# Last q rows in five loads, x tiles loaded in the last conv stage, and denominators, kv fold and first variance in another order

## The chip, the cores and the metric

The kernel runs on one core of one Trainium2 chip. The metric is the device time of one execution in microseconds (us); lower is better. Three executions of the kernel before took 5954.09, 5971.23 and 5973.67 us, and their median is 5971.23 us.

The core has a matrix engine (TensorE, in the rows PE, with its weight loads as PEld), a vector engine (VectorE, DVE), a scalar engine (ScalarE, ACT), a general one (GpSimd, POOL) and a queue that issues transfers (SyncE, SP). Each works through its own instructions in the order in which they are written, and they wait for each other on semaphores. Transfers between HBM and the on-chip memory (SBUF) are DMAs; matrix products land in PSUM banks.

## The reference

The input x has 8 images of 256 channels and 64 by 64 positions. Each image goes through a linear attention with a skip connection, and its 4096 positions then go as tokens through a switch-like mixture of 8 experts with a capacity of 5120 slots, again with a skip connection:

```python
x = x + _L0_conv_ref(_ln_c(x), ...)        # layer norm over channels, then:
#   qkv = conv2d(x, w_qkv)                                # 1x1
#   agg = conv2d(conv2d(qkv, w_dw, 5x5 depthwise), w_pw)  # second set of q, k, v
#   q, k = relu(q), relu(k); v gets a row of ones
#   vk  = einsum('bgdn,bgen->bgde', v, k)
#   out = einsum('bgde,bgen->bgdn', vk, q)
#   out = out[:, :, :DIM] / (out[:, :, DIM:] + EPS)       # the last row is the denominator
#   out = conv2d(out, w_proj), batch norm
t = t + _L0_ffn_ref(_ln_t(t), ...)         # gate, top expert, relu MLP, gather back
```

The denominator of a position needs the sums over k (kernel name `dn`) and all q channels of that position. q has two sets of 256 channels: one straight from the 1x1 convolution, one from the 5x5 convolution (agg).

## The kernel before, in words

The work before the experts is done image by image, with a loop body for images 2 to 7 and unrolled copies for the first and last. An image has six chunks of 128 channels in the order k, v, k, v, q, q (`CHUNKS`, line 24). For each chunk t the 1x1 products are laid out as a grid, spilled to HBM and read back regrouped (`conv_in`), and `conv` (PE, line 727) makes the 5x5 and the grouped 1x1 convolution of 16 groups in eight pairs p = 0 to 7. A pair's product lies in one of two PSUM banks V0 and V1, and ACT (even pairs, line 888) or DVE (odd pairs, line 1058) takes it out with a relu into one of two halves of the tile `qe`.

For the two q chunks the pairs leave the core: `q_away` (SP, line 468) writes each pair's 256 KB from `qe` to `q_rows` in HBM, and `q_back` (SP, line 475) reads rows back in a layout that has all 16 channels of a pair on 16 partitions. A read may only be issued when the writes of its last two pairs have landed, and SP waits for that in its queue. Chunk 4 comes back as one load of 128 rows into `q0`; chunk 5 comes back into `xn` in three loads of 64, 32 and 32 rows. Behind them SP loads the first tiles of two later uses of x: `load_x` (line 418, the next image's x for its layer norm) and `load_x2` (line 426, this image's x for the skip connection).

After the last convolution come:

- `fold`: the products of k and v (`vkt`) times the projection weights. `fold(0)` (PE, line 758) stands before the last chunk's convolution, `fold(1)` (PE, line 764; ACT takes its result out at line 964 into `att_w`) between the two halves of it.
- `den(r)`: denominators. `dens` (PE, line 784) multiplies `dn` with four tiles of q (c = 0 to 3: `q0`, `xn`, `q0`, `xn` in the rows) for two steps at once, each c into its own 32 rows of a V bank; c = 3 is the one that needs chunk 5 back from HBM. ACT takes the bank out (line 955), and `recip` (DVE, lines 1153 to 1157) makes the reciprocal. r = 0 lies in V0, r = 1 in V1.
- `with_bias(0)` (ACT, line 970): the skip connection's x plus a bias. ACT has it ahead of its first `den`.
- eight steps s with `attend(s)` (PE line 793 spreads the reciprocals, DVE line 1162 multiplies q by them), `proj(s-1)` (PE line 803), and in between the next image's layer norm: `add_halves` (POOL, line 561, needs the x tile), `mu` (PE line 645, then DVE line 1077), `square` (ACT line 898), `var` (PE line 653, then ACT line 905), `inverse` (DVE line 1082) and `norm`. The x tile of the next step is only loaded when DVE is done with `mu`.

The function `image` writes this order once for all engines; each engine leaves out what is not its own. The convolution's weights come from POOL (line 572), are split by ACT (line 929, high part) and DVE (line 1126, low part), and the inputs likewise (ACT line 933, DVE line 1130); PE waits for DVE's parts pair by pair.

Of the kernel before, what the change touches and what calls it, by code (L numbers as in the profile page):

```python
# [9 lines left out]
NT = NTOK // TILE  # L10
# [8 lines left out]
NCHUNK = 6  # L19
# [87 lines left out]
def image(ph, more):  # L107
# [3 lines left out]
    for t in range(NCHUNK):  # L111
# [4 lines left out]
        ph["conv"](t, 0)  # L116
        if t + 1 == NCHUNK:
            ph["fold"](1)
        if 0 < t < FIRST_Q - 1:
# [5 lines left out]
        if CHUNKS[t][0] == "v":  # L125
            ph["flush"](t)
            if t + 1 == FIRST_Q:
                ph["qkv"](t + 1)
            ph["vka"](CHUNKS[t][1])
            if t + 1 == FIRST_Q:  # L130
                ph["prep"](t + 1)
            else:
                ph["tr"](t + 1)
    ph["out"]()
    ph["den"](0)
    for half in range(2):
        ph["recip"](0, half)
    for s in range(NT + 3):
        if s % 2 == 0 and s + 2 < NT:
            ph["den"](s // 2 + 1)  # L140
        if s < NT:
            ph["attend"](s)
        if more and 1 <= s <= NT:
            ph["inverse"](s - 1)
# [8 lines left out]
        if 1 <= s <= NT:  # L153
            ph["proj"](s - 1)
        if more and s < NT:
            ph["var"](s)
# [41 lines left out]
def mixer_and_dispatch(nc, keep, D):  # L198
# [8 lines left out]
    with ExitStack() as ctx:  # L207
# [192 lines left out]
        def _(sp):  # L400
# [20 lines left out]
            def one_image(b, fills, more):  # L421
# [49 lines left out]
                def q_back(h, first, last):  # L471

                    for p in (last - 1, last):
                        hold(sp, qe_out[p % 2], (b * 8 + 4 * h + p // 2) * 16 + 32)
                    sp.dma_start(qr[2 + h][16 * first:16 * last + 16, :], D["q_rows"][h, 16 * first:16 * last + 16, :])\
                        .then_inc(q_in[h], 16)
# [22 lines left out]
                for p in range(NPAIR):  # L499
                    q_away(NCHUNK - 1, p)  # L500
                    if p == 0:
                        q_back(0, 0, NPAIR - 1)
                    if p == 4:
                        q_back(1, 0, 3)
                    if p == 6:
                        q_back(1, 4, 5)
                q_back(1, 6, 7)
                if more:
                    load_x(b, 0)
                load_x2(0)  # L510
                for s in range(NT + 1):
# [96 lines left out]
        def _(pe):  # L608
# [69 lines left out]
            def one_image(b, more):  # L678
# [96 lines left out]
                def dens(r):  # L775
                    if r >= 2:
                        pe.wait_ge(den_out, b * (NT // 2) + r - 1)
                    else:
                        pe.wait_ge(v_out[r], b * 24 + 25)
                    for par in range(2):  # L780
                        for c in range(4):
                            if r == 0 and par == 0 and c >= 2:
                                pe.wait_ge(q_in[c - 2], (b * (1, 3)[c - 2] + (1, 3)[c - 2]) * 16)
                            last = mm(Vb[r % 2][32 * c:32 * c + 32, :], dn[:, c, 16 - 16 * par:48 - 16 * par],
# [993 lines left out]
```

## Time and profile before

| | |
|---|---|
| median of three executions | 5971.23 us |
| profiled execution | 5976.05 us |
| its span | 5974.2 us |
| PE busy | 5320.7 us (89% of the span) |
| weight loads busy | 4397.5 us (74%) |
| DVE busy | 3529.0 us (59%) |
| ACT busy | 2846.7 us (48%) |
| POOL busy | 2429.5 us (41%) |

The busy times are sums over the whole span, which has stages with different limits; the change touches one stretch of each image, where the last convolution ends and the attention begins. The fourth image has it at about 1884 to 1945 us from the span's start, and the rows further below are taken from there. In the rows of a timeline the first number is the start in us, the second how long it took, and a bracket tells how long the engine had been idle and what ended that. A transfer's row is the time at which SP issued it, and the time to its landing stands in another view.

### The profile page before, as it was taken

The numbers are of one execution on the slowest core, as the hardware profiler recorded it, in microseconds if no ns is written. First come the engines' busy times: TensorE is split into PE (matmuls) and PEld (weight loads), VectorE is DVE, ScalarE is ACT, GpSimd is POOL, SyncE is SP. The second block draws the span as 40 slices with busy tenths as digits, with TensorE's granted clock in tenths as the row PEclk, the third lists the DMA queues.
The fourth block names the chain that finished last, engine by engine and source line by source line (L and its number), as shares of the span: only waits on it lengthen the run. The fifth ranks groups of instructions, "written<-read, shape, count | busy, mean of one in ns | idle before, by whom it ended". The sixth has DMA issues, their size and how long they took to land. (4 is left out here: it accounts for less than half of the span.)

```text
span 5974.2 us, 98072 instructions
## 1 busy us (share of the span) xinstructions
PE 5320.7 (89%) x32868; PEld 4397.5 (74%) x32868; DVE 3529.0 (59%) x5720; ACT 2846.7 (48%) x4642; POOL 2429.5 (41%) x1947
## 2 busy tenths in 40 slices
PE   6988898998998999889899899879999999999975
PEld 4766676776676777667677677668888888888864
DVE  4456556556655755655665575556666666666642
ACT  2334343433433434333444343337666666776642
POOL 2332442433433334143343343334555556555540
PEclk9999999999999999999999999989999999999986
DMA  5863334324424423332432442434444444444339
GB/s 170 243 196 108 125 108 126 122 82 147 145 77 138 140 83 130 115 129 90 133 119 75 150 136 81 131 99 135 159 144 154 159 153 159 158 152 134 112 99 405
DMA packets 514858, 824.21 MB, mean 138 GB/s; under 512 B 53197, under 2 KB 375318, under 8 KB 512400
## 3 DMA queue, kind: packets, MB, share of 16 engines
q1 hardware_dynamic: 457360, 698.98, 36.2%
q0 software_dynamic: 39680, 86.67, 4.4%
q10 hardware_dynamic: 17408, 33.56, 1.5%
q8 instruction: 201, 3.29, 0.2%
q14 instruction: 209, 1.71, 0.1%
HBM read 510.92 MB, written 331.11 MB: 141 GB/s over the span
## 5 line engine op out<-in xcount | busy, mean ns | idle before, releaser
L572 POOL TENSOR_TENSOR toep<-dwt,pwt 128x512 f32<-128x512 f32 x512 | 687.4, 1349 | 982.3 <-PE V L727 952.2
L1437 PE MATMUL H<-rowt,w 128*128 128x512 f32 x3408 | 838.4, 403 | 59.3 <-ACT hid L1506 51.6
L1449 PE MATMUL Y<-w,hid 128*128 128x256 f32 x6816 | 820.0, 280 | 0.0
L1437 PEld LDWEIGHTS H<-rowt,w 128*128 128x128 f32 x3408 | 644.9, 192 | 230.2 <-ACT hid L1506 72.3
L1449 PEld LDWEIGHTS Y<-w,hid 128*128 128x128 f32 x6816 | 807.5, 188 | 0.1
L672 PE MATMUL G<-xn,wq 128*128 128x512 f32 x1536 | 687.0, 603 | 32.3 <-DVE grid L1093 14.3
L727 PE MATMUL V<-conv_hi_a,toep_hi_a 128*128 128x256 f32 x2048 | 623.1, 304 | 87.1 <-issue 87.1
L727 PE MATMUL V<-conv_in,toep_hi_a 128*128 128x256 f32 x2048 | 597.5, 292 | 0.0
L672 PEld LDWEIGHTS G<-xn,wq 128*128 128x128 f32 x1536 | 288.7, 193 | 384.4 <-issue 330.8
L727 PEld LDWEIGHTS V<-conv_hi_a,toep_hi_a 128*128 128x128 f32 x2048 | 397.3, 194 | 118.7 <-issue 118.1
L1396 POOL TENSOR_TENSOR res<-res,val 128x1024 f32<-128x1024 f32 x71 | 301.8, 4251 | 374.0 <-DVE val L1542 372.4
L1569 DVE TENSOR_TENSOR hid<-act_out,hid 128x512 fp32r<-128x512 f32 x568 | 371.1, 689 | 131.7 <-ACT hid L1506 131.4
L1399 POOL DMA_INDIRECT y<-res,pick x284 | 377.0, 1327 | 137.0 <-issue 73.6
L1505 ACT ACTIVATE act_out<-H,b 128x512 f32<-128x512 f32 x568 | 407.3, 717 | 50.8 <-PE H L1437 34.8
L1407 POOL DMA_INDIRECT res<-y,pick x284 | 319.8, 1126 | 239.4 <-DMA y<-res,pick 172.7
L1506 ACT ACTIVATE hid<-H,b 128x512 fp32r<-128x512 f32 x568 | 409.6, 721 | 0.0
L727 PEld LDWEIGHTS V<-conv_in,toep_hi_a 128*128 128x128 f32 x2048 | 397.8, 194 | 5.7 <-issue 5.7
L727 PE MATMUL V<-conv_hi_a,toep_lo 128*128 128x256 f32 x1344 | 390.5, 291 | 0.0
L1533 DVE TENSOR_TENSOR w<-w2s,w 128x2048 fp32r<-128x2048 f32 x71 | 171.7, 2418 | 342.3 <-ACT w L1479 342.3
L1479 ACT ACTIVATE w<-w2s 128x2048 fp32r<-128x2048 f32 x71 | 135.9, 1914 | 485.5 <-DMA b<-in_b 485.5
L727 PE MATMUL V<-conv_hi_b,toep_hi_b 128*128 128x256 f32 x1024 | 305.4, 298 | 63.5 <-DVE toep_lo L1126 37.6
L1093 DVE COPY grid<-G 128x512 f32<-128x512 f32 x192 | 132.1, 691 | 361.6 <-PE G L672 361.6
(205 smaller groups left out, 11478.4 us busy)
## 6 DMA issues: line engine op xcount, KB each, us to landing
spill<-grid SPq DMA_DIRECT2D x192, 578.0 KB, 2.8
conv_in<-spill SPq DMA_DIRECT2D x384, 289.0 KB, 4.2
w1s<-in_w SPq DMA_DIRECT2D x71, 1024.0 KB
w2s<-in_w SPq DMA_DIRECT2D x71, 1024.0 KB, 5.9
xt<-in_x SPq DMA_DIRECT2D x128, 512.0 KB, 3.9
slots<-q SPq DMA_DIRECT2D x81, 536.0 KB, 10.0
rows<-slots SPq DMA_DIRECT2D x71, 536.0 KB, 3.6
q_rows<-qe SPq DMA_DIRECT2D x128, 256.0 KB, 2.5
```

The costliest lines, as they stand in the source:

```text
L572: nc.gpsimd.tensor_tensor(matrices(n // 2)[0][:, n % 2, :, :].rearrange("p q (c s) -> p q c s", c=8), dwt[:, t_ % 2, g, :].rearrange("p (q ...
L672: last = mm(o[:, :], wq[:, k, t_, :], xn[:, k, w * TILE:(w + 1) * TILE], start=k == 0, stop=k == 1)
L727: last = mm(o[:, at:at + 256], w[:, n % 2, q, :], v[:, g, y:y + NB, x:x + NB], start=q + hw + hx == 0, stop=q + hw == 4)
L1396: nc.gpsimd.tensor_tensor(res[par][:, :, :], res[par][:, :, :], val[par][:, :, :], ALU.add).then_inc(added, 1)
L1399: nc.gpsimd.indirect_dma_start(out=D["y1"], out_offset=bass.IndirectOffsetOnAxis(ap=pick[(four + 2) % 4][:, j:j + 1], axis=0), in_=res[par ...
L1407: nc.gpsimd.indirect_dma_start(out=res[par][:, j, :], out_offset=None, in_=D["y1"], in_offset=bass.IndirectOffsetOnAxis(ap=pick[four][:, j ...
L1437: last = mm(Hb[f % 4][:, :], w1[par][hw][:, k, 128 * f:128 * f + 128], rowt[par][hx][:, k, :], start=k + hw + hx == 0, stop=k + hw == 2)
L1449: last = mm(Yb[i][:, 256 * (j % 2):256 * (j % 2) + 256], hid[par][hh][:, f, 128 * j:128 * j + 128], w2[par][hw][:, f, :], start=f + hh + h ...
L1505: A(act_out[:, f % 4, :], Hb[f % 4][:, :], ACT.Relu, bias=b1[par][:, f:f + 1])
L1506: A(hid[par][0][:, f, :], Hb[f % 4][:, :], ACT.Relu, bias=b1[par][:, f:f + 1]).then_inc(h_out[f % 4], 1)
L1533: V.tensor_tensor(w[1][:, :, :], src[:, :, :], w[0][:, :, :], ALU.subtract).then_inc((w1_lo, w2_lo)[layer], 1)
L1569: V.tensor_tensor(hid[par][1][:, f, :], act_out[:, f % 4, :], hid[par][0][:, f, :], ALU.subtract)\
```

## The change

Five things change, on three engines' queues.

The rows of chunk 5 come back in five loads instead of three: 32, 32, 32, 16 and 16 rows, for pairs 0 and 1, 2 and 3, 4 and 5, then 6, then 7. The semaphore count for c = 3 goes from three loads to five. The first x tiles are loaded behind the write of pair 1 instead of behind the last q load. The `fold(1)` products leave the middle of the convolution and stand behind the first denominators. Those denominators take c = 0, 1 and 2 for both steps first and c = 3 for both behind them. `den(0)` stands ahead of `out`, which on ACT is `with_bias(0)`. And the first `var` stands one step later, behind the second `attend`.

```diff
         ph["conv"](t, 0)
-        if t + 1 == NCHUNK:
-            ph["fold"](1)
...
+    ph["den"](0)
+    ph["fold"](1)
     ph["out"]()
-    ph["den"](0)
...
             ph["attend"](s)
+        if more and s == 1:
+            ph["var"](0)
...
-        if more and s < NT:
+        if more and 1 <= s < NT:
             ph["var"](s)
...
-                    for p in (last - 1, last):
+                    for p in range(max(first, last - 1), last + 1):
                         hold(sp, qe_out[p % 2], (b * 8 + 4 * h + p // 2) * 16 + 32)
...
-                    if p == 4:
-                        q_back(1, 0, 3)
-                    if p == 6:
-                        q_back(1, 4, 5)
-                q_back(1, 6, 7)
-                if more:
-                    load_x(b, 0)
-                load_x2(0)
+                    if p == 1:
+                        if more:
+                            load_x(b, 0)
+                        load_x2(0)
+                    if p in (2, 4, 6):
+                        q_back(1, p - 2, p - 1)
+                q_back(1, 6, 6)
+                q_back(1, 7, 7)
...
-                    for par in range(2):
-                        for c in range(4):
+                    there, late_ = ((0, 1, 2), (3,)) if r == 0 else ((0, 1, 2, 3), ())
+                    for par, c in [(i, c) for cs in (there, late_) for i in range(2) for c in cs]:
                             if r == 0 and par == 0 and c >= 2:
-                                pe.wait_ge(q_in[c - 2], (b * (1, 3)[c - 2] + (1, 3)[c - 2]) * 16)
+                                pe.wait_ge(q_in[c - 2], (b * (1, 5)[c - 2] + (1, 5)[c - 2]) * 16)
```

SP's queue at the end of the last chunk in the first image, before, from the load of chunk 4 on (`q_rows<-qe` is a write of a pair, `xn<-q_rows` a load back, `xt0` the next image's x, `xt1` this one's):

```order
L475 DMA q0<-q_rows 128x4096
L468 DMA q_rows<-qe 128x2x256 x4
L475 DMA xn<-q_rows 64x4096
L468 DMA q_rows<-qe 128x2x256 x2
L475 DMA xn<-q_rows 32x4096
L468 DMA q_rows<-qe 128x2x256
L475 DMA xn<-q_rows 32x4096
L418 DMA xt0<-in_x 128x2x512
L426 DMA xt1<-in_x 128x2x512
```

The same place now (all lines are one higher):

```order
L476 DMA q0<-q_rows 128x4096
L469 DMA q_rows<-qe 128x2x256
L419 DMA xt0<-in_x 128x2x512
L427 DMA xt1<-in_x 128x2x512
L469 DMA q_rows<-qe 128x2x256
L476 DMA xn<-q_rows 32x4096
L469 DMA q_rows<-qe 128x2x256 x2
L476 DMA xn<-q_rows 32x4096
L469 DMA q_rows<-qe 128x2x256 x2
L476 DMA xn<-q_rows 32x4096
L469 DMA q_rows<-qe 128x2x256
L476 DMA xn<-q_rows 16x4096 x2
```

Both x loads (512 KB each) moved ahead of six pair writes and of all loads of chunk 5, and the last load is half as large with its twin right ahead of it.

PE's queue from the end of the convolution to the second denominators, before (an ISA or REGISTER_ALU row is a wait; V0 is r = 0, V1 is r = 1):

```order
L727 MATMUL V1<-conv_hi_b,toep_lo 128x256
...
L784 MATMUL V0<-q0,dn 32x512
L784 MATMUL V0<-xn,dn 32x512
L783 ISA
L784 MATMUL V0<-q0,dn 32x512
L783 ISA
L784 MATMUL V0<-xn,dn 32x512
...
L784 MATMUL V1<-q0,dn 32x512
```

The same place now, where the wait for chunk 5 is the REGISTER_ALU of line 784:

```order
L785 MATMUL V0<-xn,dn 32x512
L784 ISA
L785 MATMUL V0<-q0,dn 32x512 x2
L785 MATMUL V0<-xn,dn 32x512
L785 MATMUL V0<-q0,dn 32x512
L784 REGISTER_ALU
L785 MATMUL V0<-xn,dn 32x512 x2
L765 MATMUL T0<-wp,vkt 128x264
L765 MATMUL T1<-wp,vkt 128x264
L617 REGISTER_ALU
...
L785 MATMUL V1<-q0,dn 32x512
```

Six of the eight V0 products now stand ahead of the wait for chunk 5 instead of three, and the four products of `fold(1)` stand between V0 and V1.

ACT's queue behind its last convolution pair, before:

```order
L888 ACTIVATE qe<-V0 128x512
L967 REGISTER_ALU
L970 ACTIVATE xb<-xt1,bias 128x16x16 x4
L952 ISA
L955 ACTIVATE kt<-V0,eps 128x512
L952 REGISTER_ALU
L955 ACTIVATE kt<-V1,eps 128x512
```

The same queue now, from the first denominators on:

```order
L956 ACTIVATE kt<-V0,eps 128x512
L357 REGISTER_ALU
L965 ACTIVATE att_w<-T0 128x264
L965 ACTIVATE att_w<-T1 128x264
L357 REGISTER_ALU
L965 ACTIVATE att_w<-T0 128x264
L965 ACTIVATE att_w<-T1 128x264
L968 REGISTER_ALU
L971 ACTIVATE xb<-xt1,bias 128x16x16 x4
L953 REGISTER_ALU
L956 ACTIVATE kt<-V1,eps 128x512
```

The bias work moved from ahead of the first denominators to behind them, with the four `att_w` copies in between.

## Rows read from the trace of the kernel before

**Rows 1.** Waits, whole run: engine and line, releaser: us in total, times, longest

```profile
PE V L784 <- DMA xn<-q_rows: 71.5, 8, 9.7
...
ACT qe L888 <- DMA q_rows<-qe: 13.7, 1, 13.7
```

**Rows 2.** Timeline of SP, fourth image: start, length of issue, transfer

```profile
1887.35 12.11 SPq L468 DMA_DIRECT2D q_rows<-qe  x4
...
1908.10 0.34 SPq L475 DMA_DIRECT2D xn<-q_rows  x1
1909.57 0.37 SPq L468 DMA_DIRECT2D q_rows<-qe  x1
1913.57 0.32 SPq L475 DMA_DIRECT2D xn<-q_rows  x1
```

**Rows 3.** Timeline of PE, fourth image: start, length, line, product, idle before

```profile
1893.04 2.25 PE L764 MATMUL T<-wp,vkt 128*128 128x264 f32 x8
1894.92 0.48 PE L727 MATMUL V<-conv_hi_b,toep_hi_b 128*128 128x256 f32 x1
...
1918.33 1.06 PE L784 MATMUL V<-xn,dn 128*32 128x512 f32 x1 [9.04 <-DMA xn<-q_rows]
...
1920.90 1.06 PE L784 MATMUL V<-xn,dn 128*32 128x512 f32 x1
...
1928.71 3.78 PE L793 MATMUL G<-rec_a,zeros_and_ones 128*128 128x512 f32 x8 [4.06 <-DVE rec_a L1157]
...
1942.00 1.13 PE L645 MATMUL G<-dwt,mean_w 128*128 128x512 f32 x2 [0.23 <-POOL dwt L561]
...
1955.22 2.25 PE L793 MATMUL G<-rec_b,zeros_and_ones 128*128 128x512 f32 x8
1957.42 1.10 PE L645 MATMUL G<-dwt,mean_w 128*128 128x512 f32 x2
```

**Rows 4.** Timeline of ACT, fourth image

```profile
1898.42 0.60 ACT L888 ACTIVATE qe<-V 128x512 f32<-128x512 f32 x1 [1.76 <-PE V L727]
...
1920.79 2.70 ACT L970 ACTIVATE xb<-xt,bias 128x256 f32<-128x256 f32 x4 [14.74 <-DMA xt<-in_x]
1923.40 0.67 ACT L955 ACTIVATE kt<-V,eps 128x512 f32<-128x512 f32 x1
```

**Rows 5.** Timeline of DVE, fourth image

```profile
1892.45 1.81 DVE L1126 TENSOR_TENSOR toep_lo<-toep,toep_hi_b 128x1024 fp32r<-128x1024 f32 x1 [0.19 <-ACT toep_hi_b L929]
...
1900.57 1.22 DVE L1126 TENSOR_TENSOR toep_lo_b<-ktf,toep_hi_b 128x1024 fp32r<-128x1024 f32 x1
...
1936.33 1.74 DVE L1153 RECIPROCAL kt<-kt 128x256 f32<-128x256 f32 x1
```

**Rows 6.** DMA issues, 1880 to 1930: transfer, count, KB each, us to landing

```profile
q_rows<-qe SPq DMA_DIRECT2D x9, 256.0 KB, 2.5
q<-q_rows SPq DMA_DIRECT2D x1, 2048.0 KB, 8.1
xn<-q_rows SPq DMA_DIRECT2D x1, 1024.0 KB, 8.0
xn<-q_rows SPq DMA_DIRECT2D x2, 512.0 KB, 4.6
```

**Rows 7.** DMA issues, 1909 to 1910: the write of the last pair alone

```profile
q_rows<-qe SPq DMA_DIRECT2D x1, 256.0 KB, 3.9
```

**Rows 8.** Windows: stretch, busy time of each engine, PE clock, DMA share, GB/s

```profile
1904.00:1906.00 2.00, 2.00 (x18) 2.00 (x17) 0.00 (x0) 0.55 (x1) 0.00 (x0) 1.00 0.80 163
...
1914.00:1916.00 2.00, 0.00 (x0) 0.00 (x0) 0.00 (x0) 0.00 (x0) 0.00 (x0) 0.50 1.03 254
...
1924.00:1926.00 2.00, 0.65 (x2) 0.00 (x0) 1.90 (x2) 0.76 (x2) 0.00 (x0) 1.00 0.00 0
```

**Rows 9.** Timeline of POOL, fourth image

```profile
1891.84 1.34 POOL L572 TENSOR_TENSOR ktf<-dwt,pwt 128x512 f32<-128x512 f32 x1 [0.46 <-PE V L727]
...
1896.93 2.93 POOL L572 TENSOR_TENSOR toep<-dwt,pwt 128x512 f32<-128x512 f32 x2 [1.74 <-PE V L727]
...
1940.65 1.30 POOL L561 TENSOR_TENSOR dwt<-xt 128x512 f32<-128x512 f32 x1 [19.79 <-DMA xt<-in_x]
```

## The prediction

> **What bounds the kernel now.** Read first the waits of the whole run: PE waits for the loads of q rows eight times, once in each image, 71.5 us in all and at most 9.7 [rows 1]. So each image has a hole of about 9 us in the busiest engine, and the change is aimed at it. Then follow the fourth image's hole through the timelines; the other images show the same chain within some tenths of a us. The last convolution pair is written to HBM at 1909.57, and only when that write has landed is the last read issued, at 1913.57 [rows 2]. The write took 3.9 us [rows 7], the read 4.6 [rows 6], and PE goes on at 1918.33 after 9.04 us of nothing [rows 3]. Behind it the hole has an echo. V0 is complete at 1920.90 + 1.06 = 1921.96 [rows 3], but ACT takes it out only at 1923.40, since the bias work of 2.70 us, itself waiting for an x tile, stands ahead on its queue [rows 4]. From there the reciprocal takes 1928.71 - 1923.40 = 5.3 us, in which PE idles 4.06 [rows 3]. And the granted clock, last, has gone: it is at 0.50 (1.2 GHz) in 1914 to 1916 after the long idle, at 1.00 (2.4 GHz) in 1924 to 1926 after six us of work [rows 8], and after the second idle the first eight spreading products take 3.78 us where the same eight later take 2.25 [rows 3].
>
> **The change part by part**, per image, in the fourth one.
>
> *The fold leaves the convolution.* Its products start at 1893.04 and the convolution goes on at 1894.92 [rows 3]. Without them PE waits there for DVE's low weights, ready at 1892.45 + 1.81 = 1894.26 [rows 5]. So at most 0.66 goes; with a semaphore's way from DVE to PE I take 0.4. Everything up to the last pair's write comes that much sooner.
>
> *The last write.* Its 3.9 us are long because a 512 KB read was issued 1.5 us ahead of it (1908.10 against 1909.57) [rows 2, 7]; the median of the nine writes around is 2.5 [rows 6]. Now the read of pairs 4 and 5 can go about 2 us sooner, as the piece that held up the write of pair 5 is 512 KB and no longer 1024, and the last write has a nearly empty queue ahead. I take 2.5: a gain of 1.4, with 0 as the lower end.
>
> *The last read, of 16 rows for 32.* No row shows 16. By bytes it would lie below 4.6 by half the step from 1024 to 512 KB (8.0 - 4.6) [rows 6]: 2.9, a gain of 1.7. But 2048 KB in 128 rows took 8.1, no more than 1024 KB in 64 rows [rows 6], so rows on fewer partitions are dearer per byte. I take the nearest row, 4.6, a gain of 0. Below nothing is possible too: its twin is issued just ahead, and if the last read waits for half of it, that costs 2.3. 
>
> *The bias behind the denominators, x tiles early.* ACT now takes V0 out as it is complete: 1923.40 - 1921.96 = 1.4 us [rows 3, 4]. The late c = 3 products alone still take the same four passes behind the load, so nothing more comes from the earlier six.
>
> Up to the first spreading product that is 0.4 + 1.4 + 0 + 1.4 = 3.2 us.
>
> *The fold's new place.* It is hidden while DVE makes the reciprocal: 5.3 us of cover. At full clock it takes 1.9 (1893.04 to 1894.92) [rows 3], its last two copies on ACT some 0.8 (from 0.60 for a copy of 512 columns [rows 4]), and the V1 products half of what V0's took at half clock (1918.33 to 1921.96), 1.8: 4.5 in all, so it costs nothing. At half clock it is 3.8 + 0.8 + 3.6 = 8.2, and 2.9 stick out.
>
> *The clock.* PE idles some 2 us less and then works on through c = 3, fold and V1 with no second hole. From restart to spreading there are about 9 us of nearly unbroken work, more than the six after which the clock was back [rows 8]. So I expect the spreading at full clock, 3.78 - 2.25 = 1.5 us, and the `mu` product behind it at 1.10 [rows 3] where half clock gives some 1.8: 2.2 together; 0 if the clock stays low.
>
> *The first `var` one step on.* It no longer blocks the second spreading, but what stands behind is the second `mu`, and that starts at 1942.00, released by POOL [rows 3], whose addition at 1940.65 waited for a tile [rows 9] that is loaded only after DVE's first `mu` ended at 1936.33 [rows 5]. That chain stays as long, so I count 0.
>
> *POOL's first addition* (1.30 [rows 9]) now runs right behind its last weights, which end at 1896.93 + 2.93 = 1899.86 [rows 9], beside DVE's split at 1900.57, on which PE waits. Such a split takes 1.22 with POOL still and 1.81 with POOL in the row at 1891.84 [rows 5, 9]: between 0 and 1.3 (a whole addition), and I take 0.5 lost. The Trainium skill (SBUF — State Buffer, "SBUF: two separate sides") says that GpSimd and a VectorE operation with two SBUF inputs lock each other out for a whole instruction; the 0.6 more at 1892.45 agrees. By it the full 1.3 could be lost in each image, and the sum would be 6 us less.
>
> *The x loads in the queue* (1 MiB ahead of the write of pair 2) cost 0: that write is issued about 1891.3 (second of the four in 1887.35 to 1899.46 [rows 2]) and needed by ACT at 1898.42 [rows 4], 7.1 us on. 2.5 for itself and 4.0 for 1 MiB at the rate of the 2 MiB load [rows 6] make 6.5. That cover is thin; it is a rival.
>
> Sum: 3.2 + 2.2 - 0.5 = 4.9 us in seven images; the last has no next image's work and keeps 3.2 and about half of the clock's, 4.3: 39 us. The profiled execution took 5976.05 us (span 5974.2), so 5937; it lies 5 above the median of the runs, 5971.23, so I forecast 5932. All upper ends give 0.66 + 1.4 + 1.7 + 1.4 + 2.2 = 7.4 an image, 59 us, 5912; all lower ones (0 + 0 - 2.3 + 1.4 - 2.9 - 1.3) a loss of 5.1, 41 us, 6012.
>
> **The rivals.**
> 1. *The clock stays low and fold and V1 become the path.* For it: behind the load c = 3 works alone on a quarter of the columns, and the clock may not count that as work. Against: the fold uses the whole array. Then 3.2 - 2.9 + 0 - 0.5 = -0.2 an image: 5971 or 5973, no change.
> 2. *The pieces stand in each other's way*: write and twin leave the last landing where it was, so the change doesn't do what its first part says. For it: both reads of 16 rows and the write are out at once, and a write took 3.9 us with one read ahead [rows 7]. Then 0.4 + 1.4 + 2.2 - 0.5 = 3.5 an image, 28 us: 5943.
> 3. *Slower: the writes of chunk 5 land late behind the x loads.* ACT's relu of pair 4 waits for the write of pair 2, DVE's of pair 5 for that of pair 3, which has a 512 KB read ahead as well; both stand before splits on which PE waits. For it: ACT once waited 13.7 us for such a write [rows 1], and the queue moved only 163 GB/s with the reads back in it [rows 8], at which 1 MiB takes 6.4 us. Then the first write is 2.5 + 6.4 - 7.1 = 1.8 late, and the second by that, by 4.6 for the read and more. From 4.9 us an image it eats the gain; with 8, between that and 13.7, the kernel is 8 x 3.1 = 25 slower: 5996. Against: PE's and DMA's times above give a margin of 0.6.
>
> **How the numbers follow.** Forecast 0.60, rival 1 0.17, rival 2 0.14, rival 3 0.09. What can be told from no change is 0.3%, 18 us. The forecast and rival 2 are faster, save some 0.05 with small gains; rival 1 is no change, with a little on the slower side. So faster 0.69, same 0.21, slower 0.10. The range for 8 in 10 takes the forecast, rival 2 and the better part of rival 1: 5911 (all upper ends) to 5966.
>
> **What would show it.** Right: PE's wait for q rows down from 9.04 to about 6 to 7, the last write landing in 2.5, the last read near 4.5, no ACT wait between V0 and its copy, clock at 1.00 in the spreading, and the second `mu` still released by POOL. Wrong: a wait of ACT's or DVE's relu for `q_rows` in each image (rival 3), the spreading released by V1 rather than by the reciprocal (rival 1), a last read well over 4.6 from its issue (rival 2). The last read at 2.9 would put the time near 5918.

## The result, and the profile after

The changed kernel took 5941.88 us (median of ten executions, 5924.07 to 5954.66) beside 5967.02 for the kernel before on the same chip: a ratio of 0.9953, 95% interval 0.9937 to 0.9968, some 28 us less. The same kernel, measured again among the experiments, gave 0.9972 (0.9956 to 0.9989). The two intervals meet between 0.9956 and 0.9968, 19 to 26 us less. So it is faster, by about 0.3 to 0.5%, where 39 us of the profiled 5976, 0.65%, were forecast.

The profiled execution of the changed kernel took 5941.9 us, its span 5940.1. The two lines of the waits that answer to [rows 1] (engine and line, releaser: us in total, times, longest):

```profile
PE V L785 <- DMA xn<-q_rows: 52.5, 8, 6.9
...
ACT qe L889 <- DMA q_rows<-qe: 25.5, 4, 13.8
```

PE's hole is 19 us smaller in all, 6.5 instead of 9.0 us in the fourth image. ACT's long wait (13.7 us before, 13.8 after) stands in both kernels ahead of the first image's chunk 4, outside the changed stretch. New are three waits of 3.8 to 4.0 us, in the first, fourth and fifth image, behind the x loads as rival 3 had it; in the other images up to the seventh ACT idles 3.6 us at that place for PE's product.

The fourth image's SP queue after (start, length of issue, transfer), with the landing times of the transfers between 1866 and 1900 below it (transfer, count, KB each, median us to landing):

```profile
1870.22 0.39 SPq L419 DMA_DIRECT2D xt<-in_x  x1
1870.80 0.39 SPq L427 DMA_DIRECT2D xt<-in_x  x1
1873.30 0.37 SPq L469 DMA_DIRECT2D q_rows<-qe  x1
...
1892.08 0.36 SPq L469 DMA_DIRECT2D q_rows<-qe  x1
1892.63 2.95 SPq L476 DMA_DIRECT2D xn<-q_rows  x2
```

```profile
xn<-q_rows SPq DMA_DIRECT2D x3, 512.0 KB, 4.6
xt<-in_x SPq DMA_DIRECT2D x2, 512.0 KB, 7.3
xn<-q_rows SPq DMA_DIRECT2D x2, 256.0 KB, 3.9
```

The write of the last pair, alone, around 1892:

```profile
q_rows<-qe SPq DMA_DIRECT2D x1, 256.0 KB, 3.1
```

PE from there on (start, length, line, product, idle before), to set beside [rows 3]:

```profile
1884.53 0.39 PE L728 MATMUL V<-conv_hi_b,toep_hi_b 128*128 128x256 f32 x1 [1.43 <-DVE toep_lo_b L1127]
...
1899.18 3.62 PE L785 MATMUL V<-xn,dn 128*32 128x512 f32 x4 [6.53 <-DMA xn<-q_rows]
1902.73 2.81 PE L765 MATMUL T<-wp,vkt 128*128 128x264 f32 x8
...
1908.17 2.25 PE L794 MATMUL G<-rec_a,zeros_and_ones 128*128 128x512 f32 x8 [0.18 <-DVE rec_a L1158]
...
1913.85 0.73 PE L794 MATMUL G<-rec_a,zeros_and_ones 128*128 128x512 f32 x2 [1.45 <-DVE xn L1078]
1916.05 0.74 PE L794 MATMUL G<-rec_a,zeros_and_ones 128*128 128x512 f32 x2 [1.47 <-DVE kt L1163]
...
1919.06 1.12 PE L646 MATMUL G<-dwt,mean_w 128*128 128x512 f32 x2 [1.70 <-POOL dwt L562]
```

ACT there, beside [rows 4]: the copy of V0 waits for PE's products alone, and the bias stands behind the four `att_w` copies:

```profile
1902.84 0.69 ACT L956 ACTIVATE kt<-V,eps 128x512 f32<-128x512 f32 x1 [14.29 <-PE V L785]
...
1905.86 2.80 ACT L971 ACTIVATE xb<-xt,bias 128x256 f32<-128x256 f32 x4
```

To set runs beside each other, places are told from here on as the time since the load of chunk 4 was issued, as a mean over images 2 to 7 (in the fourth that load is at 1884.00 before, 1866.29 after). "Third spreading" is the first product that needs the second reciprocals, the last place that the change could reach directly.

| us behind the load of chunk 4 | last write | PE resumes | ACT takes V0 | spreading | second mu | third spreading |
|---|---|---|---|---|---|---|
| before | 25.6 | 34.3 | 39.4 | 44.7 | 57.9 | 71.2 |
| after | 25.8 | 33.0 | 36.7 | 42.0 | 52.9 | 67.6 |

So 5.0 us are won up to the second mu, of which 1.4 are gone again at the third spreading. From one chunk-4 load to the next an image takes 487.4 us before and 484.2 after (means of seven), 3.3 less. Seven times that and 4.7 in the last image and the experts make 27.6 of the 34.1 us between the two spans. The other 6.5 lie ahead of the first image's chunk 4, where nothing was changed, and are not the change's. From the third spreading to the next load of chunk 4, where nothing was changed, an image takes 416.2 us before and 416.5 after, so the whole gain is made ahead of that place. In the second execution of the changed kernel that was profiled the same stretch takes 414.3: one execution differs from the next by some 2 us an image where no instruction differs.

### The profile page after: what moved, and what is told of

Read it like the earlier page. It is cut to its first block and busy times, and to the rows that moved or that the text cites. A ratio compares the mean times of both kernels' runs of the same rounds, so it can differ in the third digit from the quotient of the medians.

```text
span 5940.1 us, 98104 instructions
## 1 busy us (share of the span) xinstructions
PE 5316.7 (90%) x32868; PEld 4381.5 (74%) x32868; DVE 3534.8 (60%) x5720; ACT 2847.4 (48%) x4642; POOL 2420.4 (41%) x1947
```

## The experiments

All are edits of the changed kernel, and each ratio is to the kernel before on the same chip, with its 95% interval. The first four ran together, so did the next four, and the last four, on three chips. Only the last four have the changed kernel beside them; between chips the ratios alone can be set beside each other, and most of their intervals overlap.

**The fold back inside the convolution.** Nothing else differs.

```diff
-    ph["fold"](1)
     ph["out"]()
...
         ph["conv"](t, 0)
+        if t + 1 == NCHUNK:
+            ph["fold"](1)
```

> The changed kernel, with the four kv products and their copies in the middle of the last convolution again. Theory (the move is worth the 0.4 us by which PE goes on sooner, 10.52 against 10.92 us behind the load of chunk 4, and its new place is hidden by the reciprocal): PE goes on at 10.9, the last write is issued some 0.2 to 0.4 later, the spreading still waits for the reciprocal and starts 0.2 to 0.4 later, 2 to 3 us in all: 5944. Rival (the products keep the clock up behind the load): without them PE idles 3 us between the V1 products and the spreading, the clock falls, the spreading takes 3.8 instead of 2.25 and the second mu comes 2 us later: 16 us, 5958.

Ratio 0.9980 (0.9966 to 0.9994). The last write comes at 26.5, 0.7 later than in the changed kernel, the second mu at 54.9 (2.0 later), the third spreading at 70.5 (2.9 later). In the fourth image's PE timeline:

```profile
1926.16 2.02 PE L786 MATMUL V<-xn,dn 128*32 128x512 f32 x4
1931.73 2.73 PE L795 MATMUL G<-rec_a,zeros_and_ones 128*128 128x512 f32 x8 [3.55 <-DVE rec_a L1159]
1934.26 1.91 PE L647 MATMUL G<-dwt,mean_w 128*128 128x512 f32 x2
```

Without the fold behind it PE again idles 3.55 us ahead of the spreading, the eight products take 2.73 us for 2.25, and the mu product 1.91 for 1.10. In all seven images the clock in the 2 us behind the spreading's start is at 0.50 to 0.88, in the changed kernel at 1.00. So the rival came out: the fold's new place is worth more than the 0.4 us of the convolution, and the filled second hole is what keeps the clock. Of the 0.7 at the last write 0.4 are the fold's own (in the fourth image PE goes on 10.92 us behind the load of chunk 4, in the changed kernel 10.52). For the rest, POOL's addition comes later with the fold back and falls beside DVE's larger split, of the weights, which takes 2.12 us where it takes 1.21 in the changed kernel:

```profile
1904.75 1.79 POOL L563 TENSOR_TENSOR dwt<-xt 128x512 f32<-128x512 f32 x1
1905.51 2.12 DVE L1128 TENSOR_TENSOR toep_lo_b<-ktf,toep_hi_b 128x1024 fp32r<-128x1024 f32 x1
```

**x tiles late again**, everything else as changed.

```diff
-                    if p == 1:
-                        if more:
-                            load_x(b, 0)
-                        load_x2(0)
...
                 q_back(1, 7, 7)
+                if more:
+                    load_x(b, 0)
+                load_x2(0)
```

> The changed kernel, with the first two x loads behind the last q load again, where they were before. Theory (the early x loads cost something in the convolution and bring nothing, as the bias no longer stands ahead of the denominators): the write of pair 2, which took 7.3 us with x ahead of it, lands in about 3.5, ACT's relu of pair 4 no longer waits for it, POOL's first addition no longer stands beside DVE's last splits, so the last pair's write comes about 25.1 us after the load of chunk 4 was issued instead of 25.8, and everything behind it 0.6 sooner: 8 x 0.6 = 5 us less than the changed kernel's 5942, some 5937. The bias work then waits for x until about 6 us behind the last load's issue, which is still ahead of the place where ACT reaches it. Rival (early x is what frees ACT and the layer norm): ACT's bias or the first mu waits for x again, the spreading starts later than 41.9 us behind the load of chunk 4, and the kernel is 1 to 2 us an image slower, 5950 to 5958.

Ratio 0.9948 (0.9927 to 0.9969). The last write comes at 25.1, 0.7 sooner, PE resumes 0.5 sooner and the spreading is 0.5 sooner. So the early loads cost 0.7 us at the last write and 0.5 at the spreading, and bring nothing, since the bias no longer stands ahead of the denominators. What they cost is seen ahead of pair 6. DVE's split with the early loads (first fence, the changed kernel, with POOL's addition of the x halves beside it) and with the late ones (second fence, this run):

```profile
1881.25 1.29 POOL L562 TENSOR_TENSOR dwt<-xt 128x512 f32<-128x512 f32 x1
1881.81 1.36 DVE L1131 TENSOR_TENSOR conv_in<-conv_in,conv_hi_b 128x578 fp32r<-128x578 f32 x1 [2.56 <-ACT conv_hi_b L934]
```

```profile
1904.67 0.76 DVE L1130 TENSOR_TENSOR conv_in<-conv_in,conv_hi_b 128x578 fp32r<-128x578 f32 x1 [2.18 <-ACT conv_hi_b L933]
...
1907.08 0.39 PE L727 MATMUL V<-conv_hi_b,toep_hi_b 128*128 128x256 f32 x1 [0.72 <-DVE toep_lo_b L1126]
```

The split took 1.36 instead of 0.76 beside POOL, and PE waited 1.43 instead of 0.72 for its successor. At the third spreading nothing is left of the 0.5 (68.1 against 67.6): in this run the clock fell in the second spreading of every image. In the second profile of the changed kernel, where it fell in every image too, the third spreading is at 68.4.

**Three loads again instead of five.**

```diff
-                    if p in (2, 4, 6):
-                        q_back(1, p - 2, p - 1)
-                q_back(1, 6, 6)
-                q_back(1, 7, 7)
+                    if p == 4:
+                        q_back(1, 0, 3)
+                    if p == 6:
+                        q_back(1, 4, 5)
+                q_back(1, 6, 7)
```

> The changed kernel, with chunk 5 read back in the three loads of before (64, 32 and 32 rows), x still early. Theory (the pieces are what shortened the wait): the last write lands in about 3.9 instead of 3.1, the last load in 4.6 instead of 3.9, PE's wait is 1.5 longer (8.0 for 6.5), and all behind it 1.5 later: 8 x 1.5 = 12 us, 5954. Rival (the pieces only share the same queue, and the wait went down as the denominators for c = 0 to 2 were put ahead): wait and times within 0.4 of the changed kernel's, 5942 to 5945.

Ratio 0.9954 (0.9941 to 0.9968). The last write stays at 25.8, PE resumes at 33.7, 0.7 later (0.5 later than in the second profile of the changed kernel), and the second mu is 0.85 later. So the pieces are worth 0.5 to 0.7 us at the restart. Eight times that, 4 to 6 us, is too little for the interval, and the ratio is that of the changed kernel.

**The bias ahead of the first denominators again**, on ACT alone, with x early.

```diff
-                image(dict(ln, qkv=qkv, tr=tr, prep=prep, out=lambda: with_bias(0), vka=nothing, fold=fold, den=dens,
+                image(dict(ln, qkv=qkv, tr=tr, prep=prep, out=nothing, vka=nothing, fold=fold, den=lambda r: (with_bias(0) if r == 0 else None, dens(r)),
```

> The changed kernel, with ACT's bias work ahead of its first denominators again, x still early. Theory (with x early the bias work runs while PE waits for the q rows and delays nothing, so either of the two edits would do): ACT does the 2.7 us behind its last relu, takes V0 out when it is complete, the spreading starts at 41.9 us behind the load of chunk 4 as in the changed kernel: 5942, no change. Rival (the place of the bias is what frees 1.4 us): the spreading starts 1.4 later, 8 x 1.4 = 11 us, 5953.

Ratio 0.9955 (0.9938 to 0.9971). The bias now runs at 22, while PE still convolves, and V0 is taken out at 37.0, the spreading starts at 42.4, 0.4 later than changed, of which PE's restart (33.4 for 33.0) already has all. From the restart to ACT's copy it is 3.6 us here, with the early x alone, and 3.7 in the run with x late, with the later bias alone, for 5.1 before. So either edit removes the 1.4 us by itself.

**The first var back in its place.**

```diff
-        if more and s == 1:
-            ph["var"](0)
...
-        if more and 1 <= s < NT:
+        if more and s < NT:
             ph["var"](s)
```

> The changed kernel, with the first var where it was before, ahead of the second spreading. Theory (the second mu is held by the tile that is loaded only after the first mu, so var's place is worth nothing): PE waits some 3.4 us for the squares ahead of var, the second spreading comes later, but the second mu stays at 52.8 to 53.2 us behind the load of chunk 4 and the third spreading within 0.5 of the changed kernel's mean of 67.6; the whole within 4 us of it. Rival (var's move is worth the wait that it removes): the second mu comes 1.5 to 2 us later, 12 to 14 us in seven images.

Ratio 0.9962 (0.9941 to 0.9983). The second mu is at 53.1 for 52.9: the move was worth nothing there, as forecast. The PE rows say why:

```profile
1932.67 0.65 PE L652 MATMUL T<-toep,mean_w 128*32 128x128 f32 x16 [3.53 <-ACT toep L897]
1933.24 3.50 PE L792 MATMUL G<-rec_a,zeros_and_ones 128*128 128x512 f32 x8
1936.87 1.18 PE L644 MATMUL G<-dwt,mean_w 128*128 128x512 f32 x2
```

PE idles 3.53 us once, where the changed kernel idles 1.45, 1.47 and 1.70 in three places (its PE rows above), and both reach the second mu at the same time. Behind it the order of before is better: the third spreading is at 66.6, 1.0 and 1.8 us sooner than in the two profiles of the changed kernel. From the second mu to there it is 13.3 us before, 13.5 with var back, but 14.7 and 15.2 in the changed kernel. So var's move is what gives back the 1.4 us. The total time does not show it: the ratio's interval takes in the changed kernel's.

**The second mu behind the first projection.** In the changed kernel PE waits for POOL at that mu with the projection ready behind it.

```diff
                         if more and j == 0:
                             ln["norm"](s)
+                            if s == 0:
+                                ln["mu"](1)
...
-                image(dict(ln, norm=nothing, qkv=qkv, tr=tr, prep=nothing, conv=conv, flush=lambda t_: turn_conv(t_, 7), vka=vka, fold=fold, out=out,
+                image(dict(ln, norm=nothing, mu=lambda u: ln["mu"](u) if u != 1 else None, qkv=qkv, tr=tr, prep=nothing, conv=conv, flush=lambda t_: turn_conv(t_, 7), vka=vka, fold=fold, out=out,
```

> The changed kernel, with PE's second mu behind the first quarter of the first projection instead of ahead of it. Theory (what the second mu gains is given back ahead of the third spreading, since PE waits 1.7 us for POOL's addition there, and in five of seven images the granted clock falls in that thin stretch and makes var, mu and the projection's first quarter slow): the projection starts at about 51 instead of 53.7 to 55, the clock stays at 1.00 in more images, and the third spreading starts at 65.0 to 66.0 instead of 67.6 on average: 12 to 18 us less than the changed kernel, a ratio to the kernel before of about 0.993. Rival (the third spreading is held by DVE's second reciprocal, not by PE): it stays at 67.6, no change.

Ratio 0.9938 (0.9910 to 0.9966). The projection starts at 51.8 instead of 54.5, the second mu at 56.0 instead of 52.9, and the third spreading at 65.9 instead of 67.6, 1.65 sooner. The interval of the ratio still takes in the changed kernel's 0.9953. So it was the projection that the late x tile held up, through the mu ahead of it.

**PE kept busy in the hole.** Twenty products whose result nobody reads stand ahead of those with c = 3.

```diff
+                            if r == 0 and par == 0 and c == 3:
+                                pe.wait_ge(k_out, b * 5 + 6)
+                                for _ in range(20):
+                                    mm(Kb[:, :], spread[:, 0, :], zeros_and_ones[:, 0:4, :], start=True, stop=True)
```

> The changed kernel, with twenty more products of 512 columns on PE ahead of the wait for chunk 5, into a bank that nobody reads; they fill about 5.5 of the 6.5 us of waiting. Theory (the low clock behind the wait costs 1.8 us in the c = 3 products, which stand on the path): the clock stays at 1.00 through the wait, the four late passes take 1.8 instead of 3.6, ACT takes V0 at 34.9 instead of 36.6 us behind the load of chunk 4, the spreading starts at about 40.1 instead of 41.9: 8 x 1.8 = 14 us less than the changed kernel, a ratio of about 0.993. Rival (the clock falls whatever stands there, or these products run over and hold up c = 3): the spreading at 41.9 or later, the time unchanged or some us more.

Ratio 0.9933 (0.9906 to 0.9960). The wait left behind them is 2.1 to 3.1 us in images 1 to 7; c = 3 takes 1.90 us at full clock in all images but one (3.35 in the fourth, where the clock had fallen), and the spreading comes at 41.2, 0.8 sooner. That it is not more is PE's restart, 0.65 later: the last write lands in 3.7 us instead of 3.0. In the four runs with products in this hole it takes 3.2 to 3.9 us on average, but in the run with the bias first 3.3 too, so whether the products cause it is open. At the third spreading nothing is left of it (67.6), since the clock then falls in the second spreading.

**x late, mu behind the projection and the twenty products together** (the three edits above).

> The changed kernel with three edits: x loads behind the last q load, the second mu behind the projection's first quarter, and the twenty filling products. If the three theories hold side by side: 0.3 for x, 1.8 for the clock behind the wait and 1.8 for the second mu, 3.9 us an image, some 30 us less than the changed kernel, a ratio of 0.990. Rival (they share one gain, as a later clock fall takes back what an earlier start gives): no better than the best of the single edits, 0.993.

Ratio 0.9920 (0.9895 to 0.9944). The parts do not add: PE restarts at 33.35, 0.85 later than with x late alone, as the last write takes 3.9 us; behind a wait of 2.7 to 3.1 us the clock has fallen in images 1 to 7 (c = 3 takes 3.3 to 3.6 us), and the spreading is at 42.2, no sooner than in the changed kernel. The third spreading is at 66.3. The ratio is the lowest of all here, but the changed kernel did not run beside it.

The next four were to settle where the 1.4 us between the second mu and the third spreading go, and beside them the changed kernel ran once more.

> The changed kernel itself, as the measure for the three beside it on the same chip: a ratio of 0.9953 within 0.0015, as in the first measurement, the third spreading at +66 in images whose clock is kept and at +68 to +69 in the others. If its ratio comes out well away from that, the chip or the runs count for more than the differences between these kernels.

Ratio 0.9972 (0.9956 to 0.9989), spreading 42.1, second mu 53.2, third spreading 68.4; the profiled execution took 5940.16 us where the median of twelve is 5957.12. In this execution the clock fell in the second spreading in all seven images; in the first one it had held in the second and fourth. Windows of the fourth image (stretch; length, PE, PEld, DVE, ACT and POOL busy, PE clock, DMA share, GB/s) and PE's rows there:

```profile
1924.00:1926.00 2.00, 0.53 (x3) 0.23 (x2) 2.00 (x3) 0.67 (x1) 0.00 (x0) 0.96 0.52 128
1926.00:1928.00 2.00, 1.98 (x18) 0.84 (x18) 1.59 (x3) 0.00 (x0) 0.33 (x1) 0.50 1.01 373
1928.00:1930.00 2.00, 1.02 (x2) 0.50 (x2) 0.95 (x1) 0.37 (x1) 0.93 (x1) 0.50 0.06 24
```

```profile
1928.98 2.08 PE L646 MATMUL G<-dwt,mean_w 128*128 128x512 f32 x2 [1.00 <-POOL dwt L562]
1930.85 2.84 PE L804 MATMUL T<-att_w,late 128*128 128x264 f32 x8
```

PE is busy 0.53 of the 2 us ahead of the fall, and then the mu takes 2.08 us and the first projection 2.84, where the rows after above have 1.12 for that mu, and where the same eight projection products take 1.94 at full clock in other rows.

**PE kept busy in the second spreading.** Five products that nobody reads ahead of each of its last two parts and five ahead of the second mu.

```diff
                     for c in range(4):
+                        if more and s == 1 and c >= 2:
+                            for _ in range(5):
+                                mm(Kb[:, :], spread[:, 0, :], zeros_and_ones[:, 0:4, :], start=True, stop=True)
                         o, done = bank(b, ("inv", s, c))
...
                 def mu(u):
+                    if b is not None and u == 1:
+                        for _ in range(5):
+                            mm(Kb[:, :], spread[:, 0, :], zeros_and_ones[:, 0:4, :], start=True, stop=True)
```

> The changed kernel with 15 products whose result nobody reads on PE in the second spreading: five ahead of each of its last two products and five ahead of the second mu, where PE waits 1.45, 1.47 and 1.70 us in the changed kernel; each takes about 0.2 us at full clock, so they stand beside waits. Theory (the clock falls behind these waits in five of seven images, and that gives back 1.9 us of the 5.2 gained up to the second mu): the granted clock stays at 1.00 from 42 to 64 us behind the load of chunk 4 in all images, the second mu stays at +52.8 within 0.2, and the third spreading comes at about +66.0 in every image, as now in images 2 and 4 alone, where the mean is now +67.6: some 1.6 us x 7 = 11 us less than the changed kernel, a ratio of about 0.9935. Rival (the clock falls for another reason, or images 2 and 4 are sooner by their other waits): the third spreading stays at +67.6 on average and the time is that of the changed kernel.

Ratio 0.9970 (0.9954 to 0.9986). Windows of the fourth image at the same place:

```profile
1922.00:1924.00 2.00, 1.90 (x7) 1.23 (x7) 2.00 (x2) 1.06 (x1) 0.00 (x0) 1.00 0.31 75
1924.00:1926.00 2.00, 1.79 (x20) 1.16 (x21) 1.94 (x4) 0.37 (x1) 0.00 (x0) 1.00 0.96 345
1926.00:1928.00 2.00, 1.53 (x6) 0.81 (x5) 0.95 (x1) 0.00 (x0) 1.27 (x1) 1.00 0.27 104
```

The clock stays at 1.00 in all seven images, the second mu at 53.2 (53.2 in the changed kernel beside it), and the third spreading comes at 66.4 instead of 68.4. So the theory holds as far as the third spreading: the give-back is the clock, 2 us an image when it falls. But the time is that of the changed kernel. Of the 2 us, 1.7 are lost some 159 us behind the load, in six of the seven images; in the changed kernel beside it that place is undisturbed in six of seven. It is the same wait in both. First this run's fourth image, then the changed kernel's:

```profile
2033.14 3.52 PE L810 MATMUL T<-att_w,kt 128*128 128x264 f32 x8 [1.54 <-ACT xb L977]
```

```profile
2036.72 2.04 PE L804 MATMUL T<-att_w,kt 128*128 128x264 f32 x8 [1.54 <-ACT xb L971]
```

PE waits 1.54 us for the same release, and behind it the eight products take 3.52 us in one and 2.04 in the other. The windows of 1 us around it, again of this run and then of the changed kernel, show the clock:

```profile
2032.24:2033.24 1.00, 0.10 (x1) 0.10 (x1) 0.62 (x4) 1.00 (x3) 0.00 (x0) 1.00 1.02 303
2033.24:2034.24 1.00, 1.00 (x3) 0.79 (x4) 0.86 (x1) 0.03 (x1) 0.42 (x2) 0.65 0.54 156
2034.24:2035.24 1.00, 1.00 (x4) 0.77 (x3) 0.09 (x1) 0.00 (x0) 0.77 (x1) 0.50 0.00 0
```

```profile
2035.00:2036.00 1.00, 0.19 (x2) 0.10 (x1) 0.67 (x5) 1.00 (x3) 0.00 (x0) 1.00 0.45 135
2036.00:2037.00 1.00, 0.28 (x1) 0.28 (x2) 0.52 (x4) 0.85 (x2) 0.11 (x1) 1.00 1.02 303
2037.00:2038.00 1.00, 1.00 (x6) 0.84 (x6) 0.91 (x1) 0.00 (x0) 0.31 (x2) 1.00 0.38 103
```

The granted clock fell behind the thin stretch in the one and not in the other. Why, at equal length of the wait, is not settled here.

**The parts that seemed to pay, together:** thirty products in the first hole instead of twenty, the mu behind the projection, var back.

> The changed kernel with the second mu behind the first projection, the first var back in its old place, and 30 products whose result nobody reads ahead of the c = 3 products. Theory (the three gains stand at different places and add up): c = 3 passes in about 1.95 us at full clock in every image, since the wait left behind 30 products is about 0.5 us where 20 left 2.1 to 3.1; spreading at +41.0 for +42.0, third spreading at about 67.6 - 1.0 - 1.65 = +65, a ratio of about 0.990 to 0.9915. Rival (30 products delay the last read or the restart, or what is won is given back by a clock that falls later): third spreading not before +65.9, as with the second mu moved alone, ratio 0.993 to 0.994.

Ratio 0.9927 (0.9904 to 0.9949; 5925.45 us beside 5957.12 for the changed kernel). It is the fastest of the four on this chip, and its interval lies clear of the changed kernel's, but the parts do not add. The wait left behind the thirty products is at most 0.56 us, the clock holds through c = 3, and the spreading comes at 41.0, 1.1 sooner. But the third spreading comes at 65.9 on average, not at 65: var in its old place idles PE 3.53 us, and the clock falls there in all seven images. The fourth image's rows:

```profile
1907.72 1.90 PE L787 MATMUL V<-xn,dn 128*32 128x512 f32 x4
...
1921.81 1.08 PE L652 MATMUL T<-toep,mean_w 128*32 128x128 f32 x16 [3.53 <-ACT toep L903]
1922.82 3.78 PE L796 MATMUL G<-rec_a,zeros_and_ones 128*128 128x512 f32 x8
```

**The same with five products more ahead of each of the last two parts of the second spreading.**

> The same with five more such products ahead of each of the last two products of the second spreading. Theory (the clock that falls in the second spreading costs about 1 us there): clock at 1.00 from the restart to +64, third spreading some 0.5 to 1 us sooner than without them, ratio 0.988 to 0.990. Rival (DVE, not PE, sets the time between the spreading and the third one once the second mu is moved): third spreading within 0.2 of the kernel without them, or later by the products themselves (10 x 0.2 = 2 us at most).

Ratio 0.9961 (0.9947 to 0.9974), third spreading 67.7, 1.7 us later than without them. With var back PE has no waits at those two places, so the products stand on the path: five of them took 2.31 us at the fallen clock in the fourth image. So the run does not show what a kept clock is worth there; whether the products would pay in the 3.53 us ahead of var was not run.

## Why the prediction was right or wrong

The forecast of 5932 lies 10 us under the measured 5941.88, inside the range. A part of that closeness is luck: the forecast went out from 5971.23, the median of three executions; from 5967.02, the median of ten, it would have been 5928 and 14 off. The mechanism held up to the second mu: 4.9 us were forecast there and 5.0 measured, though three terms (POOL's addition, the last write, the last read) were off and nearly cancelled. Behind the second mu one term failed, var's move. Per image:

- *Fold out of the convolution*, taken 0.4: 0.4 where PE goes on (10.52 for 10.92 us behind the load), and 0.5 at the last write by the run with x late, which has no addition of POOL's in that stretch (25.1 for 25.6 before).
- *POOL's addition beside DVE's split*, taken −0.5: −0.7 by the run with x late (25.1 for 25.8). It is the split on `conv_in`, 1.36 for 0.76 in the fourth image, that stretched, and PE's wait ahead of pair 6 that doubled. The Trainium skill (SBUF — State Buffer, "SBUF: two separate sides") speaks of an exclusive lock for a whole instruction; the trace agrees closely. In 69 images of these profiles that split starts during POOL's addition, and whenever it starts, it ends 0.61 to 0.68 us behind the addition's end. So the loss is about what is left of the addition when the split starts, and nears the worst case of 1.3 only where both start together. With the fold's 0.5 the last write comes 0.2 later than before (25.8 against 25.6), where 0.1 later was implied.
- *Last write*, 3.9 to 2.5: in the fourth image it landed in 3.1, over all eight images in 2.9 on average for 4.0 before, a gain of 1.1 instead of 1.4, though the read of pairs 4 and 5 was issued 2.8 us ahead of it and not 1.5. That is nearer to the 2.5 that I took, not at it.
- *Last read*, taken at 4.6 for 32 rows: the last 16 rows landed in 3.9 in the fourth image, but over the eight images in 4.1 on average (3.9 to 4.6) for 4.6 before, and in the second profile of the same kernel in 4.4 (4.1 to 5.0). So the gain is 0.2 to 0.5, nearer to the 0 that I took than to the 1.7 by bytes. The rule of the ports in the Trainium skill (SBUF — State Buffer, "Door 1: The DMA port swizzle"), by which 16 partitions would have saved nothing, thus agrees with most of what is seen, and the measurement decides on the rest. Write and read together gave 1.5 us, nearly the forecast's 1.4: PE resumes 8.7 us behind the last write before, 7.2 after. By the run with three loads 0.5 to 0.7 of that is the pieces; the rest is not taken apart.
- *Bias behind the denominators*, 1.4: from the restart to ACT's copy 5.1 us before and 3.65 after, 1.5. Right; but the bias would have been early enough with the x tiles early too.
- *Fold hidden in the reciprocal*: yes, from the copy to the spreading 5.3 us before and after. In the fourth image 0.18 us of idle is left ahead of the spreading, so the cover is nearly used up.
- *Clock*, 2.2: the spreading at 2.25 instead of 3.78 us and the mu at 1.10, as forecast [rows 3].
- *x loads in the queue*, 0: the write behind them landed in 7.3 us in the fourth image, 0.8 more than the 6.5 that I had against 7.1 of cover. ACT's relu of pair 4 waits for it in three images. In the fourth image of the runs with the bias first, with var back and with x late that relu comes 13.9 us behind the load alike, and yet the last write comes at 25.8, 25.8 and 25.1; in the changed kernel the relu comes at 14.3 and the last write at 25.8 too. So the 0.7 is POOL's, and this wait cost next to nothing: a split that starts later still ends with POOL's addition. Rival 3 was near but did not decide. The wait of 13.7 us that spoke for it lies elsewhere.
- *Var moved*, 0: right at the second mu, which POOL still releases, and wrong behind it. I ended the sum at the second mu and took the gain as given. With var moved PE is thin in the second spreading, where it waits three times for DVE and POOL, and in five of seven images of the first profile, in all seven of the second, the granted clock fell to 0.50 over the mu and the projection behind it. That costs 1.4 us up to the third spreading in the one and 1.8 in the other.

That var's move is the cause of this, the run with var back shows (13.5 us from the second mu to the third spreading, as before the change); that it acts through the clock, the run with PE kept busy there (13.2 us, and the clock at 1.00). Rival 1 named the clock as the danger, but at the wrong place.

That this is what the measured time lacks of the forecast is not shown. Seven times 1.4 is some 10 us, about the 11 that the 28 lack of 39. But in the run with PE kept busy the clock fell later instead and the time stayed, and in the second profile of the changed kernel the give-back is the larger one while an image takes 482.8 us from load to load, 4.6 less than before and not 3.3. Why the total falls short stays open; the spread of 2 us an image between executions is as large as what is looked for.

The clock also goes with most of what differs from image to image. With the time at the lower level in each image worked out from the granted clock of stretches of 10 us, as (1 − clock) × 2 × 10, it is 30.6 us an image before and 20.9 after. Over 98 images, seven of each of the fourteen profiles here, each such us above its kernel's mean goes with 0.43 us more of the image's time (correlation 0.88). The Trainium skill (TensorE: Matmul & The Clock Gate, "HAM oscillation — how this bites in real kernels") prices throttled time at 1 − 1.2/2.4 = 0.5 of itself, and the 0.43 is near it; that the rest is time in which PE idled anyway is likely, not shown.

## What to carry to other kernels

When a hole in the busiest engine is shortened, follow the sum past the next wait and past the one behind it: where that engine then waits in short pieces for others, its clock can fall and hand back part of the gain, and a term that is 0 at one wait need not be 0 at the next, as var's move here. A gain of 2 us an image at one place is not yet a gain in the time, since a fall of the clock at a later thin place can cost as much. And fill a hole with work that must be done anyway, as the fold here: out of the convolution it was worth 0.4 us, and with the clock that it kept some 2 us up to the second mu.

## What the runs showed of the hardware

That the same wait of 1.54 us, for the same release, is followed by a fallen clock in one run and not in another (3.52 against 2.04 us for the same eight products) I had not expected; so a gain of 2 us at one place can come with a loss of 1.7 at another, and single profiles of one kernel differ by that. The last load of 256 KB onto 16 partitions landed in 4.1 and 4.4 us on average in the two profiles of the changed kernel (3.9 to 5.0), beside 4.6 for 512 KB onto 32: half the bytes saved about a tenth at most. And a DVE split of two SBUF tiles that starts during a POOL addition of 1.29 us ends 0.61 to 0.68 us behind that addition, whenever it starts, and is shown as longer and not as waiting: 1.36 us in one image and 1.75 in others of the same kernel, where it takes 0.76 alone. With the fold back the order is reversed: the split started 0.19 us ahead, and POOL's addition was the one shown as longer, 1.79 us.
